# Row maxima of two PSUM banks taken by one reduction, and a new order of steps

## The edit

One PSUM tile `mxp` of two banks takes the place of two tiles. The two matmuls of a query tile write its halves, and only the second signals. VectorE takes the maximum over all 1024 elements in one reduction that writes the negated maximum straight into `nmx`; `mxs` and the step `negmax` are gone. The first matmul of a query tile waits until the reduction of the tile before is done, the second waits for nothing. `kflag` and `nmx` are transposed into parts of the same PSUM tile. The list of steps has a new order.

```diff
--- before.py
+++ after.py
@@ -133,7 +133,6 @@
         qk = sb("qk", [P, N])
         qkh, qkl = sb("qkh", [P, N], F32R), sb("qkl", [P, N], F32R)
         va = [sb(f"va{k}", [P, NT, VA]) for k in range(2)]
-        mxs = sb("mxs", [P, NT, 2])
         nmx = sb("nmx", [P, NT])
         pT = [sb(f"pT{k}", [P, NT, HALF]) for k in range(2)]
         prv = sb("prv", [P, NT])
@@ -158,7 +157,7 @@
 
 
         work = ctx.enter_context(nc.psum_tensor("work", [P, 2, HALF], F32))
-        mxp = [ctx.enter_context(nc.psum_tensor(f"mxp{k}", [P, HALF], F32)) for k in range(2)]
+        mxp = ctx.enter_context(nc.psum_tensor("mxp", [P, 2, HALF], F32))
         stp = [ctx.enter_context(nc.psum_tensor(f"stp{k}", [P, HALF], F32)) for k in range(2)]
         pvp = [ctx.enter_context(nc.psum_tensor(f"pvp{k}", [P, HALF], F32)) for k in range(2)]
         workf = work[:].rearrange("p a b -> p (a b)")
@@ -176,7 +175,7 @@
         dt_small cd_exp dt_sum dt_sumr cd_turned exT_ready abT_ready hT_done hT_ready h_done h_ready g_done g_ready y_done t1_ready
         t1b_ready t_stats t_rstd u1_ready u1_turned u1T_ready kabs_ready kflag_ready qk_done qkz_ready qk_ready qkh_ready
         qkl_ready qhi_ready khi_ready parts_high parts_low mask_done kt_ready kmask_ready v_done vz_ready va_ready
-        mx_done mx_read negmax_ready mrow_done nt_ready mrow_ready st_done exp_ready pv_done pv_rinv o_ready
+        mx_done mx_read mrow_done nt_ready mrow_ready st_done exp_ready pv_done pv_rinv o_ready
         o_stats o_rstd on_ready ong_ready t2_ready t2_stats t2_rstd u2_turned u2T_ready
         gate_done lg_ready eg_ready gate_chain ohb_ready pos_done slot_ready rowid_ready rowprob_ready""".split()
         s = {n: sem(n) for n in names}
@@ -194,22 +193,22 @@
 
 
 
-        steps = ["x_turn", ("mx", 1, 0), ("mx", 1, 1), ("st", 0, 0), ("st", 0, 1), ("xs", 0), ("u1n", 3),
-                 ("st", 0, 2), "kflag", ("st", 0, 3), "u1_turn", ("st", 0, 4), ("st", 0, 5), ("xs", 1), "qk",
-                 ("mx", 1, 2), "pos", ("st", 0, 6), ("st", 0, 7), ("mx", 1, 3), ("mx", 1, 4), "qk_lrelu", "v",
-                 ("pv", 0, 0), ("mx", 1, 5), ("mx", 1, 6), "qk_high", ("pv", 0, 1), ("mx", 1, 7), ("negmax", 1),
-                 ("ln2s", 0), "bcdt", ("mrow", 1), ("ln2s", 1), ("pv", 0, 2), ("ln2n", 0), "mask", "bT_turn",
-                 ("ln2n", 1), ("ln2n", 2), ("ln2n", 3), ("pv", 0, 3), "scatter", ("st", 1, 0), ("st", 1, 1),
-                 "qk_low", "conv", "ln2g", "dt", ("st", 1, 2), ("st", 1, 3), ("mx", 0, 0), "dt_exp", ("st", 1, 4),
-                 ("ln3s", 0), ("ln3s", 1), ("st", 1, 5), ("mx", 0, 1), ("st", 1, 6), ("st", 1, 7), ("mx", 0, 2),
-                 "asm", "cd_turn", ("pv", 1, 0), "h", ("mx", 0, 3), "hh", "t1b", "g", ("mx", 0, 4), ("mx", 0, 5),
-                 "y", ("ts", 0), ("pv", 1, 1), ("mx", 0, 6), ("mx", 0, 7), ("negmax", 0), "u2_turn", ("u1n", 0),
-                 ("ts", 1), ("pv", 1, 2), ("mrow", 0), ("u1n", 1), ("u1n", 2), ("pv", 1, 3), "gate"]
+        steps = ["x_turn", ("mx", 1, 0), ("mx", 1, 1), ("st", 0, 0), ("xs", 0), ("st", 0, 1), ("xs", 1), ("u1n", 3),
+                 ("st", 0, 2), ("st", 0, 3), "u1_turn", ("st", 0, 4), "kflag", ("st", 0, 5), "pos", "qk",
+                 ("st", 0, 6), ("mx", 1, 2), ("mx", 1, 3), ("st", 0, 7), "v", ("pv", 0, 0), ("mx", 1, 4),
+                 ("mx", 1, 5), "qk_lrelu", ("pv", 0, 1), ("mx", 1, 6), ("mx", 1, 7), "qk_high", "bcdt", ("ln2s", 0),
+                 ("ln2s", 1), ("mrow", 1), ("pv", 0, 2), "bT_turn", ("ln2n", 0), ("ln2n", 1), "mask", ("ln2n", 2),
+                 ("ln2n", 3), ("pv", 0, 3), "conv", ("st", 1, 0), "ln2g", "dt", "scatter", ("st", 1, 1),
+                 ("mx", 0, 0), ("st", 1, 2), ("ln3s", 0), "qk_low", ("st", 1, 3), "t1b", ("st", 1, 4), ("mx", 0, 1),
+                 "dt_exp", "asm", ("st", 1, 5), ("st", 1, 6), ("st", 1, 7), "cd_turn", ("ln3s", 1), ("mx", 0, 2),
+                 ("pv", 1, 0), "h", ("mx", 0, 3), "hh", ("mx", 0, 4), "g", ("mx", 0, 5), "y", ("ts", 0),
+                 ("pv", 1, 1), ("mx", 0, 6), ("u1n", 0), ("u1n", 1), "u2_turn", ("mx", 0, 7), ("ts", 1), ("u1n", 2),
+                 ("pv", 1, 2), ("mrow", 0), ("pv", 1, 3), "gate"]
         ROUTE = ("ln2s", "ln2n", "ln2g", "ln3s", "u2_turn", "gate")
         LATE = ("pos", "scatter")
         PROJ = (("u1n", 3), "u1_turn", "kflag", "qk", "mask", "qk_lrelu", "qk_high", "qk_low", "v",
-                ("mx", 0), ("negmax", 0), ("mrow", 0))
-        ATT = ("t1b", "st", "pv", ("mx", 1), ("negmax", 1), ("mrow", 1))
+                ("mx", 0), ("mrow", 0))
+        ATT = ("t1b", "st", "pv", ("mx", 1), ("mrow", 1))
 
         def batch(i, c):
 
@@ -576,13 +575,10 @@
             def mx_read(b, c, n):
 
                 qt = 4 * c + n // 2
-                dve.wait_ge(s["mx_done"], b * 16 + (c * 8 + n + 1))
-                v.reduce_max(mxs[:, qt, n % 2:n % 2 + 1], mxp[n % 2][:], AX).then_inc(s["mx_read"], 1)
-
-            def negmax(b, c):
-                dve.wait_ge(s["mx_read"], b * 16 + (c * 8 + 8))
-                v.tensor_reduce(nmx[:, 4 * c:4 * c + 4], mxs[:, 4 * c:4 * c + 4, :], AX, ALU.max,
-                                negate=True).then_inc(s["negmax_ready"], 1)
+                if n % 2 == 1:
+                    dve.wait_ge(s["mx_done"], b * 8 + (c * 4 + n // 2 + 1))
+                    v.tensor_reduce(nmx[:, qt:qt + 1], mxp[:].rearrange("p a n -> p (a n)"), AX, ALU.max,
+                                    negate=True).then_inc(s["mx_read"], 1)
 
             def one(st, b, m, k):
                 first = early(b, 1)
@@ -658,12 +654,12 @@
                     dve.wait_ge(s["mask_done"], b + 1)
                     if not first:
                         dve.wait_ge(s["kmask_ready"], b * 16)
-                    v.tensor_copy(kt[:], mxp[1][0:NT, 0:P]).then_inc(s["kt_ready"], 1)
+                    v.tensor_copy(kt[:], mxp[0:NT, 1, 0:P]).then_inc(s["kt_ready"], 1)
                 if what == "mrow":
                     dve.wait_ge(s["mrow_done"], b * 2 + (j + 1))
                     if not first:
                         dve.wait_ge(s["mrow_ready"], b * 32 + (16 * j - 16))
-                    v.tensor_copy(nt[j][:], mxp[0][0:Q4, 0:P]).then_inc(s["nt_ready"], 1)
+                    v.tensor_copy(nt[j][:], mxp[0:Q4, 0, 0:P]).then_inc(s["nt_ready"], 1)
                 if st == "qk_high":
                     dve.wait_ge(s["qk_ready"], b + 1)
                     if not first:
@@ -707,8 +703,6 @@
                     dve.wait_ge(s["t2_ready"], b + 1)
 
                     stats(rows[k][:, :, 0:C], bn3, mv3, var3, negm3, j, s["t2_stats"], b, 1e-5)
-                if what == "negmax":
-                    negmax(b, j)
                 if st == "gate":
                     gc = s["gate_chain"]
                     cnt = [0]
@@ -790,13 +784,15 @@
             def mx(b, k, c, n):
 
                 qt = 4 * c + n // 2
-                if not (isinstance(b, int) and b == 0 and c == 0 and n < 2):
-                    pe.wait_ge(s["mx_read"], b * 16 + (c * 8 + n - 1))
+                if n % 2 == 0 and n >= 2:
+                    pe.wait_ge(s["mx_read"], b * 8 + (c * 4 + n // 2))
                 if n == 0 and not (isinstance(b, int) and b == 0 and c == 0):
 
                     pe.wait_ge(s["nt_ready"], b * 2 + c)
-                mm(mxp[n % 2][:], qhi[k][0:U + 1, qt * P:(qt + 1) * P], khi[k][0:U + 1, (n % 2) * HALF:(n % 2 + 1) * HALF],
-                   start=True, stop=True).then_inc(s["mx_done"], 1)
+                last = mm(mxp[:, n % 2, :], qhi[k][0:U + 1, qt * P:(qt + 1) * P],
+                          khi[k][0:U + 1, (n % 2) * HALF:(n % 2 + 1) * HALF], start=True, stop=True)
+                if n % 2 == 1:
+                    last.then_inc(s["mx_done"], 1)
 
             def one(st, b, m, k):
                 first = early(b, 1)
@@ -873,8 +869,8 @@
 
                     pe.wait_ge(s["kflag_ready"], b + 1)
                     if not first:
-                        pe.wait_ge(s["mx_read"], b * 16)
-                    nc.tensor.transpose(mxp[1][0:NT, 0:P], kflag[:], ident[:]).then_inc(s["mask_done"], 1)
+                        pe.wait_ge(s["mx_read"], b * 8)
+                    nc.tensor.transpose(mxp[0:NT, 1, 0:P], kflag[:], ident[:]).then_inc(s["mask_done"], 1)
                 if st == "v":
                     pe.wait_ge(s["qkz_ready"], b + 1)
                     for t in range(NT):
@@ -902,8 +898,8 @@
                 if isinstance(st, tuple) and st[0] == "mrow":
                     c = st[1]
 
-                    pe.wait_ge(s["negmax_ready"], b * 2 + (c + 1))
-                    nc.tensor.transpose(mxp[0][0:Q4, 0:P], nmx[:, 4 * c:4 * c + 4], ident[:]).then_inc(s["mrow_done"], 1)
+                    pe.wait_ge(s["mx_read"], b * 8 + (c * 4 + 4))
+                    nc.tensor.transpose(mxp[0:Q4, 0, 0:P], nmx[:, 4 * c:4 * c + 4], ident[:]).then_inc(s["mrow_done"], 1)
                 if isinstance(st, tuple) and st[0] == "pv":
                     c, n = st[1], st[2]
```

## The program it belongs to

```python
def reference(x, ...):
    x = conv_block(x)                 # layer norm, 1x1 conv, grouped 3x3 conv, softmax, two einsums, + x
    t = to_tokens(x)                  # 32 images of 1024 tokens with 128 channels
    # attention within a batch of 1024 tokens (u = layer norm of t):
    q, k, v = lrelu(u @ Wq + bq), lrelu(u @ Wk + bk), lrelu(u @ Wv + bv)
    scores = q @ k.T / sqrt(64)
    masked = where(key_mask == 0, NEG_FILL, scores)
    probs  = softmax(masked, axis=-1)     # needs the maximum of each of the 1024 rows
    t = t + gamma * layer_norm(probs @ v + u) + beta
    # mixture of 8 experts, one expert per token, with a capacity
    t = t + ffn_top1(layer_norm(t))
    return from_tokens(t)
```

## Baseline

| | |
|---|---|
| time, median of 3 runs | 2539.6 us (2538.68 to 2546.04) |
| the profiled execution's own time | 2546.04 us |
| its span in the trace | 2544.0 us |
| TensorE matmul busy | 2253.7 us (89%) |
| VectorE busy | 1937.9 us (76%) |
| ScalarE busy | 1225.0 us (48%) |
| GpSimd busy | 1069.5 us (42%) |
| mean granted TensorE clock | 0.936 |

### Profiler output for the unedited kernel

The page is one execution under the profiler, slowest core; times in us unless marked ns, Lnnn a source line. Parts: engine busy times, 40 slices in busy tenths (PEclk is TensorE's granted clock), DMA queues, the critical chain, the costliest instruction groups (busy, mean ns, idle before and its releaser), DMA issues. The chain is left out here.

```text
span 2544.0 us, 44383 instructions
## 1 busy us (share of the span) xinstructions
PE 2253.7 (89%) x14479; PEld 1842.3 (72%) x14479; DVE 1937.9 (76%) x6164; ACT 1225.0 (48%) x2274; POOL 1069.5 (42%) x1292
## 2 busy tenths in 40 slices
PE   4899999999999999999999999988399988999945
PEld 2577777777777777777777777766388877888934
DVE  2568788788888778887888887886388988889922
ACT  1243444444444344453444434442377766767712
POOL 2114333443334433344333443334366655666610
PEclk8699999999999999999999999998699999999955
DMA  8111111211122111121111211111122222222268
GB/s 335 64 50 43 51 43 51 66 45 51 43 51 68 43 51 43 51 67 44 51 43 51 67 43 49 33 44 34 54 68 58 74 79 62 82 64 72 72 216 317
DMA packets 103026, 183.89 MB, mean 72 GB/s; under 512 B 19968, under 2 KB 59087, under 8 KB 102817
## 3 DMA queue, kind: packets, MB, share of 16 engines
q1 hardware_dynamic: 79776, 132.64, 18.1%
q0 software_dynamic: 18432, 31.86, 4.0%
q10 hardware_dynamic: 4608, 16.78, 1.6%
HBM read 60.39 MB, written 93.45 MB: 60 GB/s over the span
## 5 line engine op out<-in xcount | busy, mean ns | idle before, releaser
L920 PE MATMUL pvp<-va,pT 128*128 128x129 f32 x4096 | 531.2, 285 | 1.2 <-ACT pT L521 1.2
L920 PEld LDWEIGHTS pvp<-va,pT 128*128 128x128 f32 x4096 | 509.9, 201 | 11.1 <-ACT pT L521 3.1
L1073 POOL DMA_INDIRECT token_rows<-res x320 | 375.4, 1173 | 237.9 <-DVE res L1199 151.8
L1248 PEld LDWEIGHTS e_yp<-w2s,hid 128*128 128x128 f32 x2560 | 335.6, 193 | 67.8 <-ACT hid L1116 29.0
L1248 PE MATMUL e_yp<-w2s,hid 128*128 128x128 f32 x2560 | 344.0, 278 | 28.5 <-ACT hid L1116 24.0
L580 DVE TENSOR_REDUCE mxs<-mxp 128x1 f32<-128x512 f32 x512 | 333.8, 683 | 18.7 <-PE mxp L798 13.9
L435 POOL DMA_INDIRECT expert_slots<-rows,slot_i x256 | 272.6, 1065 | 96.4 <-issue 90.6
L392 POOL TENSOR_TENSOR rstd<-var,neghalf 128x4 f32<-128x4 f32 x128 | 131.1, 1025 | 393.4 <-DVE negm L571 393.0
L521 ACT ACTIVATE pT<-stp 128x512 f32<-128x512 f32 x512 | 277.9, 595 | 18.0 <-issue 9.5
L1116 ACT ACTIVATE hid<-e_hp,b1c 128x512 f32<-128x512 f32 x320 | 219.1, 685 | 134.8 <-PE e_hp L1240 108.5
L892 PE MATMUL stp<-qhl,klh 128*128 128x512 f32 x512 | 237.3, 464 | 28.4 <-ACT pT L521 15.5
(11 more groups left out here) (203 smaller groups left out, 4391.9 us busy)
## 6 DMA issues: line engine op xcount, KB each, us to landing
expert_slots<-fill SPq DMA_DIRECT2D x32, 660.0 KB, 18.8
e_rows<-expert_slots SPq DMA_DIRECT2D x80, 264.0 KB
xs<-in_x SPq DMA_DIRECT2D x32, 512.0 KB, 3.5
token_rows<-rows SPq DMA_DIRECT2D x32, 512.0 KB
f_rows<-token_rows SPq DMA_DIRECT2D x32, 512.0 KB, 5.4
out<-f_cols ACTq DMA_DIRECT2D x32, 512.0 KB, 5.3
qhl<-qkh SPq DMA_DIRECT2D x32, 256.0 KB, 3.2
klh<-qkh SPq DMA_DIRECT2D x32, 256.0 KB, 3.8
```

The lines of the kernel that those rows point to most:

```text
L920: last = mm(pvp[qt % 2][:, 0:VA], pT[c][:, kt, n * P:(n + 1) * P], va[k][:, kt, :], start=(kt == 0), stop=(kt == NT - 1))
L1073: g.indirect_dma_start(out=tokens, out_offset=bass.IndirectOffsetOnAxis(ap=res[half][:, q, TOKEN:TOKEN + 1].bitcast(I32), axis=0), in_=res ...
L1248: last = mm(yp[half][:, q, :], hid[f][:, q * P:(q + 1) * P], w2s[par][:, f, :], start=(f == 0 and q == 0), stop=(f == FC - 1), skip_group_ ...
```

## On the chip

Slower: a run takes 0.84% more time than it did.

The kernel became slower: 2564.5 us (median of 12 runs, 2560.5 to 2572.6) against 2545.2 us before (median of 12 runs). The ratio is 1.0084, with a 95% interval of 1.0069 to 1.0100. The profiled execution of the kernel after took 2572.64 us, its span is 2570.9 us.

What follows compares the result with a forecast made beforehand. TensorE was taken to bound the token stage; 1.2 us less idle time a batch over 32 batches gave at most 38 us, less a third for waits elsewhere: 2514 us predicted, between 2488 and 2545.

Steps and rivals of the forecast that it cites:

- TensorE sets the pace: Token stage, 800 to 1650 us: TensorE idle for only some 48 us, or 3.0 us in each batch of about 53 us.
- idle time taken from it comes back as time: Token stage: no matmul is added or removed, so the possible gain is part of TensorE's 3.0 us idle time a batch.
- 1.2 us of idle time a batch go: TensorE, token stage: about 1.8 us of 3.0 us idle a batch stay; 1.2 us go, 38 us at most over 32 batches.
- the 26 us forecast: Whole kernel: at most 38 us less, with a third taken off for waits that the order makes elsewhere.
- a wait of about 1.1 us would come at mx 0,4: Only hh stands between mx 0,3 and mx 0,4; TensorE waits about 1.1 us there, covering the old wait for hs.
- the waits for hs, for abT and for the maxima would go: TensorE's idle per batch: hs 0.53, abT 0.51, maximum 0.82 us; hs covered at mx 0,4, abT by 0.4 us more.
- the new order helps the st matmuls that wait for ScalarE: The exponential of dt stands a step further from these st matmuls; 0.36 us a batch was idle for an exponential.
- VectorE is relieved by 1.5 us a batch: Sixteen reductions of 0.683 us become eight of about 1.21 us; counts only where TensorE waits for VectorE.
- a slower kernel would come from serialised pairs that wait at three or four places a batch: Token stage: such waits cost 1 us more each way; some 30 us slower, chance of slower 0.14.
- the 2570 us named for this case: Whole kernel's time if serialised pairs wait at three or four places a batch: some 30 us more.

## Looking back

### Why the prediction was wrong

The main cause of the outcome: with one tile, the next pair of mx matmuls can't start until a reduction of 1.22 us has read the last pair, and at one place of every batch, between mx 0,3 and mx 0,4, too little work of TensorE stands between them. It stands still there for 0.95 us, and TensorE's granted clock falls from 2.4 to 1.2 GHz more often: for 102.4 us in 28 batches of the steady token stage, in place of 78.5 us. With four useless matmuls put into this wait alone the kernel took 2542.4 us, against 2564.5 us with the wait empty and 2545.2 us before. With two tiles and two reductions in the same new order, where the wait doesn't exist, it took 2543.0 us.

- That TensorE sets the pace, and that idle time taken from it comes back as time: the first half held, the second is the step that failed. The forecast turned 1.2 us less idle time a batch into time one for one, as if TensorE's work were a fixed sum at a steady clock. In the 28 batches its idle time did fall, from 83.4 to 70.9 us, but its busy time rose from 1399.0 to 1429.7 us with no matmul added. The larger part of this already shows at full clock, where a batch had 48.7 us of busy time before and 49.4 us after, which used up the idle time saved; with the new order and two tiles it was 49.5 us, so it comes with the order. The low clock came on top: a batch of the kernel after takes 51.98 us at full clock and 53.4 or 55.0 us where the clock falls once or twice. Of the 18.2 us by which the 28 batches grew, 16.3 us are the low clock's (what they took beyond 28 batches at full clock, 45.2 us after less 28.9 us before). The profile before showed a clock of 0.97 in this stage, and I took it as full and left out its low stretches.
- That 1.2 us of idle time a batch go: mis-sized as well. 0.44 us a batch went (83.4 less 70.9 us in 28 batches). At full clock the change gave nothing, 51.98 us against 51.91 us a batch. At a steady clock there would have been no gain in place of the 26 us forecast; the low clock then made a loss of it.
- That a wait of about 1.1 us would come at mx 0,4: it came, at that one place and with 0.95 us. As idle time it was in the sum; what it does to the clock was not.
- That the waits for hs, for abT and for the maxima would go: those for hs and abT went. The total for the maxima stayed, since the new wait took the place of the old ones: 15.1 us from 800 to 1650 us, against 13.1 us.
- That the new order helps the st matmuls that wait for ScalarE: they stood idle more, 19.9 us from 800 to 1650 us against 12.5 us. Without a wait a st starts about 0.5 us after the one before, and its exponential takes 0.60 us on ScalarE. By these rates three st in a row run into ScalarE even without the 0.68 us exponential of dt, which also stands in its queue there. I had looked at how far that one stands from them, not at the rates of the two engines.
- That VectorE is relieved by 1.5 us a batch, which counts only where TensorE waits for it: the size was about twice too large. A reduction of 1024 elements takes 1.22 us, as forecast. But the forecast counted sixteen short ones at their mean of 0.683 us, 10.9 us a batch, where the group was busy for 10.4 us (166.9 us in sixteen batches), as two in a row take 1.28 us together in the timeline. In the 28 batches VectorE's busy time fell from 1208.4 to 1188.7 us, 0.70 us a batch, and none of it shows in the time.
- That a slower kernel would come from serialised pairs that wait at three or four places a batch: one place was enough. That the 2570 us named for this case lie near the 2564.5 us measured is luck, as the path was another.

The Trainium skill, in "TensorE: Matmul & The Clock Gate", section "A second HAM failure mode: psum-queue depth-cycling", tells of a kernel whose matmul groups are so often parted by small pauses that the clock swings between its two levels and throughput suffers. The traces here agree in part: filling one pause of 0.95 us a batch took 41 us of low clock out of 28 batches, but the 61.4 us that were left came without that pause. The same page, in "Terms", puts the price of throttled time at that time times the withheld share of the pulses, which is half of it at 1.2 GHz. The traces show a little less: a low stretch of 3.41 us made a batch of the kernel after 1.42 us longer, and 45.2 us were lost to 102.4 us of low clock.

Three things stay open. With the wait at mx 0,4 filled the clock still fell twelve times in the 28 batches, seven times behind the same place and five times behind matmuls that follow each other without a wait; what decides where it falls was not found. Filling that wait also removed the low stretches behind an earlier wait for an exponential, which itself is unchanged. And the new order with two tiles, whose full batch of 51.57 us is 0.34 us shorter than that of the kernel before, is in the whole kernel not faster than before by more than the measurement's uncertainty (ratio 0.9984, 0.9960 to 1.0008).

### What to carry to other kernels

Fewer, longer instructions on a helping engine pay only if the bounding engine doesn't wait for them; a buffer given up to make them long turns a hidden read into a wait, here of 0.95 us. When TensorE sets the pace, read the granted clock in small stretches, batch by batch, before summing idle time: a pause of a microsecond may cost little itself and more in the clock behind it. To tell the two apart, put useless matmuls into the pause; if the time falls, the clock had a part in it. And compare the engine's busy time in two batches at the same clock: idle time that a new order saves can come back there, as 0.7 us a batch did here.

### What was not expected of the hardware

The low stretches recur as a pattern over several batches. In the kernel after, batches of 51.98, 53.4 and 55.0 us follow each other in this order from 326 us to the end of the steady stage without an exception. In the kernel before the pattern is longer and changes on the way. Pauses of the same length in every batch therefore do not bring a low stretch in every batch, and a mean clock of 0.97 can hide a third of the batches at full speed.
